# Earlier head ones on GpSimd, and the first FFN weights in two loads ahead of the output's weights

## The diff under test

- `masks()` moves ahead of the first `root` on GpSimd, so it runs right behind `identity()`; `plus_half` is set on VectorE before the first tile's statistics.
- `w1` is loaded in two halves of 1024 columns (512 KB each) with a semaphore each, issued before `wo0` and no longer after it.
- Each `weight_abs` waits for the half that it reads; the two semaphores `s_abs_psum` become one.

```diff
+        s_w1 = [sem(f"w1_loaded{i}") for i in range(2)]
...
-        s_abs_psum = [sem(f"abs_psum{n + 1}") for n in range(2)]
+        s_abs_psum = sem("abs_psum")
...
             sp.dma_start(wv0_sb[:, :, :].rearrange("p c n -> p (c n)"), wv0).then_inc(s_wv0, 16)
+            for i in range(2):
+                half = slice(i * F, (i + 1) * F)
+                sp.dma_start(w12[:, 0, half], w1[:, half]).then_inc(s_w1[i], 16)
             sp.dma_start(wo0_sb[:, :, :].rearrange("p c n -> p (c n)"), wo0).then_inc(s_wo0, 16)
-            sp.dma_start(w12[:, 0, :], w1).then_inc(s_w1, 16)
             sp.dma_start(w12[:, 1, :], w2).then_inc(s_w2, 16)
...
             def weight_abs(n, i):
-                if i == (0, 0)[n]:
-                    act.wait_ge((s_w1, s_w2)[n], 16)
+                act.wait_ge(s_w2 if n else s_w1[i // 2], 16)
...
             fixed(minus_half[:, :], -0.5)
+            fixed(plus_half[:, :], 0.5)
             stats(A0[0], x_in[0][:, :], s_x[0], 16)
...
             centre_rows(A0[1])
-            fixed(plus_half[:, :], 0.5)
             fixed(ones[:, :], 1.0)
...
             identity()
+            masks()
             root(A0[0].rstd, A0[0].var_eps, minus_half, A0[0].s_stats, 4, A0[0].s_rstd)
-            masks()
             root(A0[1].rstd, A0[1].var_eps, minus_half, A0[1].s_stats, 4, A0[1].s_rstd)
```

More of the change, by code:

```diff
@@ L296, in flamingo_kernel @@
         s_x = [sem(f"x_loaded{t}") for t in range(T)]
+        s_w1 = [sem(f"w1_loaded{i}") for i in range(2)]
         s_wq0 = [sem(f"wq0_loaded{o}") for o in range(C)]
-        (s_consts, s_keys_in, s_wv0, s_wo0, s_w1, s_w2, s_layer1, s_ew0, s_ew1, s_gates_in, s_small) = (
-            sem(n) for n in ("consts_loaded", "keys_in_loaded", "wv0_loaded", "wo0_loaded", "w1_loaded", "w2_loaded",
+        (s_consts, s_keys_in, s_wv0, s_wo0, s_w2, s_layer1, s_ew0, s_ew1, s_gates_in, s_small) = (
+            sem(n) for n in ("consts_loaded", "keys_in_loaded", "wv0_loaded", "wo0_loaded", "w2_loaded",
                              "layer1_loaded", "experts_loaded0", "experts_loaded1", "gates_loaded",
@@ L551, in weight_sum @@
                     pe.wait_ge(A0[0].s_probsT_low, 3)
-                pe.matmul(dst, ones[:, :], abs_sum[:, n, 0:SUMS[n]], start=True, stop=True).then_inc(s_abs_psum[n], 1)
+                pe.matmul(dst, ones[:, :], abs_sum[:, n, 0:SUMS[n]], start=True, stop=True).then_inc(s_abs_psum, 1)
             def gate_rows():
@@ L1155, in weight_abs @@
             def weight_abs(n, i):
-                if i == (9, 2)[n]:
-                    dve.wait_ge((s_w1, s_w2)[n], 16)
+                dve.wait_ge(s_w2 if n else s_w1[i // 2], 16)
                 V.tensor_reduce(abs_sum[:, n, i:i + 1], piece(SUM_CUTS, w12, n, i), AX.X, ALU.add,
@@ L1161, in weight_sum @@
             def weight_sum(n, src):
-                dve.wait_ge(s_abs_psum[n], 1)
+                dve.wait_ge(s_abs_psum, n + 1)
                 V.tensor_reduce(w_sum[:, n:n + 1], src, AX.X, ALU.add).then_inc(s_mean[n], 1)
```

## The program it belongs to

```python
x = x + tanh(g_xattn[0]) * xattn(layernorm(x), ctx, Wq, Wk, Wv, Wo)          # L0
x = x + tanh(g_ffn[0])   * bitlinear(gelu(bitlinear(layernorm(x), w1, b1)), w2, b2)
x = x + tanh(g_xattn[1]) * xattn(layernorm(x), ctx, W_q, W_kv, W_proj)       # L1
x = x + tanh(g_ffn[1])   * top1_expert(layernorm(x))

def weight_quant(w):                       # of w1 and of w2
    scale = 1.0 / clip(mean(abs(w)), 1e-5)
    return clip(round(w * scale), -1, 1) / scale
```

## Baseline

| what | value |
| --- | --- |
| time, median of three | 71.87 us |
| profiled execution's own time | 72.63 us |
| its span on the slowest core (3) | 70.8 us |
| spans of cores 0 to 7 | 70.5, 70.5, 70.3, 70.8, 70.0, 70.1, 69.7, 69.8 us |
| busy: PE, PEld, DVE, ACT, POOL | 88%, 57%, 76%, 64%, 50% |
| mean granted TensorE clock, core 3, core 0 | 0.976, 0.995 |

### Profiler output for the unedited kernel

How to read it: one execution, slowest core, us unless ns; L and a number is a source line. 1 busy time by engine, 2 the same in 40 slices (tenths; PEclk the granted TensorE clock), 3 DMA queues, 4 the chain that set the end, 5 groups by cost and what they waited for, 6 DMA issues and landing times.

```text
span 70.8 us, 1536 instructions; the slowest of 8 cores (69.7 to 70.8 us)
## 1 busy us (share of the span) xinstructions
PE 62.0 (88%) x538; PEld 40.1 (57%) x538; DVE 53.8 (76%) x165; ACT 45.4 (64%) x109; POOL 35.6 (50%) x63
## 2 busy tenths in 40 slices
PE   4997599979799999999959997998898999999930
PEld 2446476468475957432757775485776464454720
DVE  4253158483999989998999969559479999999960
ACT  0703122699999999899998988999974635120000
POOL 3000049200557977499420989994997769400000
PEclk9999757999999999999999999999999999999999
DMA  0978999999889994000000000000000000000022
GB/s 2 245 79 197 333 278 250 324 319 342 242 58 283 328 412 176 0 0 9 0 0 0 5 0 0 9 0 0 0 0 0 9 0 0 0 0 0 5 74 74
DMA packets 2880, 7.18 MB, mean 101 GB/s; under 512 B 686, under 2 KB 1846, under 8 KB 2232
## 3 DMA queue, kind: packets, MB, share of 16 engines
q1 hardware_dynamic: 2724, 7.05, 34.2%
q10 hardware_dynamic: 148, 0.03, 0.2%
HBM read 6.82 MB, written 0.26 MB: 100 GB/s over the span
## 4 chain that ended last, share of the span: by engine, by line
PE 43%; ACT 26%; DVE 10%; DMA 8%; issue 7%; SPq 2%; DVEq 0%
DMA wq_sb<-wq 8%; PE bank L642 6%; DVE e_acc L1363 6%; ACT a0t_probsT L804 6%; ACT a0t_probs L830 5%; PE bank L456 5%; ACT w_r L856 5%; PE bank L542 4%; PE bank L428 4%; PE bank L473 4%; PE bank L408 3%; PE bank L600 3%; PE bank L506 3%; ACT f_hid L897 3%; PE bank L592 2%
## 5 line engine op out<-in xcount | busy, mean ns | idle before, releaser
L1584 POOL TENSOR_TENSOR ew_low<-ew,ew_high 128x512 f16<-128x512 f32 x8 | 9.1, 1157 | 0.2
L1549 POOL TENSOR_TENSOR a0t_rstd<-a0t_var_eps,minus_half 128x1 f32<-128x1 f32 x2 | 1.1, 556 | 14.2 <-DVE ones L1116 8.4
L1129 DVE TENSOR_TENSOR a0t_probsT<-bank,a0t_probsT 128x512 f16<-128x512 f32 (+1 forms) x12 | 6.6, 596 | 1.0 <-ACT a0t_probsT L804 0.8
L1363 DVE SCALAR_TENSOR_TENSOR e_acc<-bank,e_mix_w,e_acc 128x256 f32<-128x256 f32 x14 | 6.5, 480 | 0.3
L1578 POOL TENSOR_SCALAR ew<-ew 128x512 f32<-128x512 f32 x8 | 4.9, 618 | 2.3 <-ACT ew_high L804 1.9
L1592 POOL TENSOR_SCALAR w_r<-w,w_inv 128x512 f32<-128x512 f32 x8 | 5.4, 691 | 1.3 <-DVE w_inv L1174 1.3
L804 ACT ACTIVATE a0t_probsT<-bank 128x512 f16<-128x512 f32 (+1 forms) x12 | 5.7, 525 | 0.2
L506 PE MATMUL bank<-first,a0t_probs 128*128 128x128 f32 x40 | 5.6, 280 | 0.2 <-ACT a0t_probs L830 0.2
L864 ACT ACTIVATE w_t<-w_r,minus_magic 128x512 bf16<-128x512 f32 x8 | 5.4, 716 | 0.0
L663 PE MATMUL bank<-warm 128*64 128x512 bf16 x10 | 4.4, 601 | 0.9 <-DVE warm L1116 0.9
L506 PEld LDWEIGHTS bank<-first,a0t_probs 128*128 128x128 f32 x40 | 4.3, 141 | 0.9 <-ACT a0t_probs L830 0.7
(11 more groups left out here) (198 smaller groups left out, 167.1 us busy)
## 6 DMA issues: line engine op xcount, KB each, us to landing
w<-w SPq DMA_DIRECT2D x2, 1024.0 KB, 10.8
ew<-experts SPq DMA_DIRECT2D x2, 1024.0 KB, 17.5
layer_sb<-layer SPq DMA_DIRECT2D x1, 1024.0 KB, 14.3
first<-pack_a SPq DMA_DIRECT2D x1, 333.0 KB, 3.1
x_in<-x SPq DMA_DIRECT2D x2, 128.0 KB, 4.0
wq_sb<-wq SPq DMA_DIRECT2D x2, 128.0 KB, 5.2
wv_sb<-wv SPq DMA_DIRECT2D x1, 256.0 KB, 5.6
wo_sb<-wo SPq DMA_DIRECT2D x1, 256.0 KB, 6.2
```

Of the source, the lines that this page charges most:

```text
L1129: V.tensor_tensor(a.probsT[1][:, 4 * b:4 * b + n, :].rearrange("p c s -> p (c s)"), a.bank(b)[:, 0:n * P], a.probsT[0][:, 4 * b:4 * b + n, ...
L1363: V.scalar_tensor_tensor(e.acc[step % 2][:, :], e.expert_psum(n), e.mix_w[:, n:n + 1], before[:, :], ALU.mult, ALU.add).then_inc(e.s_acc, 1)
L1584: G.tensor_tensor(ew_low[:, c, 2 * g:2 * g + 2, :].rearrange("p e n -> p (e n)"), ew[:, c, 2 * g:2 * g + 2, :].rearrange("p e n -> p (e n) ...
```

## Forecast, written ahead of the run

The slowest core, core 3, was taken to set the time: 0 on cores 1, 2 and 3, -0.6 us on core 0, the slowest staying near 70.8 us of span. Forecast 71.7 us, within 71.1 and 72.2.

## Measured

Run time went up by 2.9%.

The changed kernel took 74.18 us (median of 4, 73.80 to 75.16) against 71.93 us for the kernel before (median of 4). The ratio is 1.0294, with a 95% interval of 1.0237 to 1.035. In some executions the cores of a die run slower as a group, and the ratios here leave these out, so they differ a little from the quotient of the medians. The profiled execution took 74.4 us, with a span of 72.6 us on core 4. Spans of cores 0 to 7: 72.0, 70.7, 72.0, 71.7, 72.6, 70.9, 71.9, 72.5 us. All but cores 1 and 5 show a mean granted TensorE clock of 0.976 or less.

A forecast was written before the change was run, and what follows sets the result against it.

The forecast's parts named there:

- the slowest core would lose nothing to the late wo0: Core 3, taken as slowest: VectorE asks for wo0 at 13.79 us, when it just lands; loss 0.
- the cost ended with the start of the second tile's scores: Second tile's scores on core 2: 13.7 + 0.7 + 1.2 = 15.6 us against 15.51 before; nothing counted after that.
- head_ones no longer holds the subtraction, and the first softmax starts 1.0 us earlier: First tile, core 2 and most others: the 1.02 us wait for head_ones goes, so the softmax starts about 1.0 us earlier.
- The slowest core has a slow start and gains nothing: Core 3, early matmuls at a lower clock: subtraction starts at 13.20 us without waiting for head_ones; gain 0, core 1 alike.
- wo0 lands at about 13.7 us and holds VectorE for 1.3 us: Core 2, behind w1: VectorE wants wo0 at 12.38 us, stalls about 1.3 us, and the gained 1.0 us is gone.
- a landing near 13.0 was to leave a gain of 0.6 us: Core 0, where w1 had landed at 13.0 us: about 0.6 us of the earlier softmax stays.
- On core 3 VectorE asks for wo0 when it just lands, so nothing is lost: Core 3, sums of the output weights: VectorE asks for wo0 at 13.79 us, as it lands; loss 0.
- The way to a slower time that the forecast named: Second softmax hangs on the value blocks on every core, wo0 0.5 us later, core 3's scores slip: 72.5 us.

## Afterwards

### Why the prediction was wrong

Forecast were 71.7 us (71.1 to 72.2) and no change as the likeliest outcome. Measured was a ratio of 1.029, 74.18 us. Two steps failed: that the slowest core would lose nothing to the late wo0 (in the profiled execution every core's VectorE stood 1.5 to 3.1 us for it), and that the cost ended with the start of the second tile's scores, which put the fall of TensorE's clock at nothing (it fell on six of eight cores).

**The main cause.** The output's weights wo0 were issued behind the 1 MB of w1, landed at 14.0 us where they had landed at 10.3 (core 2), and held VectorE for 2.0 to 3.1 us on seven of eight cores and 1.5 on one. Their sums stood in VectorE's list ahead of the value blocks, which the second tile's scores wait for. With wo0 put back ahead of w1 and all else as changed the kernel was level with the one before (ratio 1.0009, 0.996 to 1.0058); with the loads left in the new order and the sums moved behind the value blocks it was 0.7% faster (0.9931, 0.9889 to 0.9973). The new order alone, without the early head_ones, cost 2.3% (interval of the ratio 1.0169 to 1.0299).

**"head_ones no longer holds the subtraction, and the first softmax starts 1.0 us earlier": right in mechanism.** It had been waited for 1.02 us on core 2. The subtraction of the row maximum moved from 12.67 to 11.18 us there, about 0.9 us of it because the first scores also came earlier in this execution (7.67 against 8.56). That leaves 0.6 us for the change itself on this core; on core 0, where the first scores started as before (8.18 against 8.22), the subtraction moved by 1.4 us (12.78 to 11.38).

**"The slowest core has a slow start and gains nothing": borne out for the early head_ones, and no bound on the loss.** With only the load order undone, the median core was 0.7 us shorter (69.5 against 70.2 us) but the slowest core was not (70.9 against 70.6), and the time did not move.

**"wo0 lands at about 13.7 us and holds VectorE for 1.3 us": mechanism right, sizes off.** It landed at 13.8 to 15.0 us. VectorE also reached the sums earlier (11.85 us on core 2, where the forecast kept the 12.38 of the kernel before), so it stood 2.24 us there. The second tile's scores started at 16.08 us, where 15.6 was forecast. On core 0, where a landing near 13.0 was to leave a gain of 0.6 us, wo0 landed at 14.0 and VectorE stood 2.05 us.

**"On core 3 VectorE asks for wo0 when it just lands, so nothing is lost": wrong.** This took core 3's late schedule of one trace as its schedule. In the changed kernel core 3 had a quick start (first scores at 7.77 us) and waited 2.1 us for wo0. A wait for a load that lands at a fixed time grows by whatever is gained ahead of it.

**What was missing: the clock.** The sum ended when the scores started. But TensorE had been idle for 2.53 us, and on six of eight cores its mean clock fell to 0.953 to 0.976. On core 2 the clock averaged 0.68 from 16 to 21 us, and the 16 score matmuls took 1.41 us for 0.81. In one and the same execution, the two cores that kept the clock spanned 70.7 and 70.9 us, having stood 2.1 and 2.2 us for wo0. Four of the six that lost it had stood as long (2.05 to 2.24 us) and spanned 71.7 to 72.6, with a median of 72.0. So the low clock costs a core that gets it an estimated 1.2 us. Of the time, where about 2.1 us were lost in all (0.029 x 71.93), its share is less certain. With ten filler matmuls in the wait every core kept its clock and the loss fell from 2.9% to 1.7%, which is 0.9 us, although the filler delayed the scores on six cores, by 0.1 to 1.2 us. With the new load order alone only two cores lost the clock behind the stall, the loss was 2.3% all the same, and one core with the full clock took 71.8 us after TensorE had stood 2.81 us, against 72.2 for the slowest. How the loss divides between the late scores and the clock was not settled.

**The way to a slower time that the forecast named: near in mechanism, too small.** It had wo0 0.5 us later and core 3 hit as well, for 72.5 us. wo0 came up to 1.3 us later than forecast and core 3 was hit; the clock was not in it.

### What to carry to other kernels

When a load moves back in the queue, look for the first instruction that needs it and for what stands behind that instruction in the same engine's list; if it is cheap and wanted late, move it down first. A stall of TensorE can cost twice, once as time and once as the clock of the stretch after it: here 0.50 of full speed for over three microseconds on core 2. And where the slowest of eight cores is the time, a gain counts only if the slowest cores get it (0.7 us on the median core moved nothing here), while a loss on any core counts in full once that core is the slowest. A wait read from one core of one trace is no property of that core: cores 1 and 3 had the slow start in the trace before the change, no core had it in the trace after, and cores 0 and 2 had it with the load order undone.

### What the runs showed that was not expected

- The same stall of about 2.1 us for wo0 left two cores (1 and 5) at a granted clock of 1.00 and brought four down, in one execution. Nor did the length of the stall decide it: core 6 lost the clock after TensorE had stood 1.77 us, and with the new load order alone core 5 kept it after 2.81 us.
- The early matmuls took nearly twice as long on some cores, while the recorded clock stood at 1.00. With only the load order undone, the eight matmuls of the first tile's queries took 2.00 us on core 0 against 1.10 on core 1, and the granted clock of core 0 was 1.00 in that stretch. The record of the clock alone did not show these slow starts; the durations did.
